# Three feed-forward tiles of one expert moved among the last attention tiles, with the expert weights taken in order of counts

## What was changed

- The groups of routing stay, but after the second (12 tiles) VectorE also ranks the experts by their counts so far, and finds the rows of three tiles of the sorted order: with 12 tiles routed, the leading expert has at least three full tiles. The three are gathered during the last attention tile.
- Weights are loaded in the order of those counts, by an address read from a register; the first units are split before the last attention steps end. RAW, the ring of raw weight units, has 3 buffers where it had 4.
- The three tiles (numbered 16 to 18 in the table BESIDE) are run in pieces between the stages of the chain of tiles 14 and 15, through one PSUM bank for their turns and the down product. The filler matmuls at those places are gone.
- The table for the other 16 sorted tiles is computed after the last routing, in another form. These 16 run as the 19 did. The last two experts' down weights are loaded once all scatters have landed.
- Buffers in SBUF are placed anew, since tiles of the feed-forward part now live beside attention's.

```diff
-SCATTER_EVERY = 3
+SCATTER_EVERY = [3, 2]
 REGION = TOKENS
-SLOTS = (EXP - 1) * REGION // P + SORTED
+SLOTS = EXP * REGION // P
 FILL = 8
+
+
+FIRST = 3
+SURE = 3
+REST = SORTED - FIRST
...
-BUSY = {("z_turn", 0, 0): 9, ("q_turn", 0, 0): 12, ("z_turn", 0, 1): 5, ("out_proj", 0, 15): 5, ("xo_turn", 0, 14): 10,
-        ("scores", 3, 15): 4, ("probs_turn", 0, 15): 11, ("probs_v", 0, 15): 3, ("xo_turn", 0, 15): 1, ("xattn_out", 0, 15): 1}
-BUSY_ROUTING = 22
-BUSY_RANKS = 12
+BUSY = {("z_turn", 0, 0): 9, ("q_turn", 0, 0): 12, ("z_turn", 0, 1): 5}
 BUSY_LAST = 20
 UNITS = 2 * EXP * CH
-EARLY = {0: None, 1: ("out_turn", 0), 2: ("out_turn", 1), 3: ("xa_norm", 0), 4: ("z2_norm", 0), 5: ("z2_turn", 0), 6: ("xq", 0),
-         7: ("probs_sum", 1), 8: ("probs_turn", 0), 9: ("probs_turn", 2), 10: ("probs_v", 0)}
-BESIDE_COUNT = 1
-EARLY_UNITS = len(EARLY)
-RAW = 4
+
+BESIDE = {
+    ("z2_turn", 0, 14): [("ff_turn", 0, 16), ("ff_norm", 1, 16), ("ff_stats", 2, 16)],
+    ("scores", 0, 14): [("weights_high", 3, 16)],
+    ("xq", 0, 15): [("weights_low", 3, 16), ("weights_high", 4, 16)],
+    ("probs_v", 0, 14): [("weights_low", 4, 16), ("weights_high", 5, 16), ("weights_low", 5, 16), ("ff_gate", 0, 16)],
+    ("scores", 0, 15): [("weights_high", 6, 16), ("weights_low", 6, 16), ("ff_gate", 1, 16), ("ff_value", 0, 16)],
+    ("scores", 1, 15): [("weights_high", 7, 16), ("ff_value", 1, 16), ("ff_hid", 0, 16), ("weights_low", 7, 16)],
+    ("scores", 2, 15): [("ff_hid", 1, 16), ("ff_turn", 1, 16), ("weights_high", 8, 16), ("ff_norm", 2, 16)],
+    ("scores", 3, 15): [("ff_down", 0, 16)],
+    ("probs_exp", 1, 15): [("ff_gate", 0, 17), ("ff_gate", 1, 17)],
+    ("logits", 2, 14): [("ff_value", 0, 17)],
+    ("logits", 3, 14): [("ff_value", 1, 17), ("ff_hid", 0, 17)],
+    ("probs_turn", 2, 15): [("weights_low", 8, 16), ("weights_high", 9, 16), ("weights_low", 9, 16), ("weights_high", 10, 16),
+        ("ff_hid", 1, 17)],
+    ("xo_turn", 0, 15): [("weights_low", 10, 16), ("ff_turn", 2, 16)],
+    ("logits", 0, 15): [("ff_down", 1, 16), ("ff_gate", 0, 18), ("ff_gate", 1, 18)],
+    ("logits", 3, 15): [("one_hot", 2, 15), ("ff_value", 0, 18), ("weights_high", 11, 16), ("ranks", 2, 15),
+        ("weights_low", 11, 16), ("weights_high", 12, 16), ("weights_low", 12, 16), ("ff_value", 1, 18), ("ff_hid", 0, 18),
+        ("ff_hid", 1, 18), ("table", 0, 15), ("scatter", 12, 15), ("scatter", 13, 15), ("scatter", 14, 15),
+        ("scatter", 15, 15), ("ff_gather", 3, 15), ("ff_gather", 4, 15), ("weights_high", 13, 16), ("weights_low", 13, 16),
+        ("weights_high", 14, 16), ("weights_low", 14, 16), ("weights_high", 15, 16), ("weights_low", 15, 16),
+        ("ff_down", 2, 16)],
+    ("probs_v", 0, 13): [("ff_stats", 1, 16)],
+}
+
+BEFORE = [("weights_high", 0, -7), ("weights_low", 0, -5), ("weights_high", 1, -4), ("weights_low", 1, -3), ("weights_high", 2, -2),
+          ("weights_low", 2, -1), ("ff_stats", 0, -3), ("ff_norm", 0, -1)]
+RAW = 3
 IDLE_POSITIONS = 8
...
+                if r == len(ROUTED) - 2:
+                    for n in range(3):
+                        at += 1
+                        put(at, "decide", n, t, order)
+                        load[at][0] += COST["decide"][0]
                 for n in range(ROUTED[r - 1] if r else 0, t + 1):
-                    at += SCATTER_EVERY
+                    at += SCATTER_EVERY[r]
                     put(at, "scatter", n, t, order)
-
+                if r == len(ROUTED) - 2:
+                    for n in range(FIRST):
+                        at += 1
+                        put(at, "ff_gather", n, t, order)
+
+    for name, n, at in BEFORE:
+        placed[last - 1 + at].append((TILES, len(placed[last - 1 + at]), name, n, TILES))
     here = []
     for entries in placed:
...
+            sp.wait_ge(perm_ready, 1)
+            expert = [sp.value_load(perm_i[0:1, q:q + 1], min_val=0, max_val=EXP - 1) for q in range(EXP)]
+
             def load_raw(n):
-                e, c, a = n // (2 * CH), n // 2 % CH, n % 2
+                q, c, a = n // (2 * CH), n // 2 % CH, n % 2
                 if n >= RAW:
                     sp.wait_ge(wlo_ready, n - RAW + 1)
-                sp.dma_start(raw[:, n % RAW, :], w_v[e, c * P:(c + 1) * P, a * HID:(a + 1) * HID])\
-                    .then_inc(raw_in[n % RAW], 16)
+                sp.dma_start(raw[:, n % RAW, :], w_v[bass.ds(expert[q], 1), c * P:(c + 1) * P, a * HID:(a + 1) * HID]
+                             .rearrange("e p n -> p (e n)")).then_inc(raw_in[n % RAW], 16)
+
+            def load_down(q):
+                sp.dma_start(wps[:, q], w_proj[bass.ds(expert[q], 1)].rearrange("e (c p) n -> p (e c) n", p=P))\
+                    .then_inc(ffn_w[q], 16)
+
+            sp.wait_ge(side_ready, job_count("qkv", NQ - 1, TILES - 1))
+            sp.wait_ge(s_ready, group_start[GROUPS * (TILES - 1)])
+            for n in range(RAW):
+                load_raw(n)
 
             sp.wait_ge(bd_ready, 2 * CH * BATCH)
             sp.wait_ge(side_ready, job_count("v_turn", 2, 1))
-            for n in range(RAW):
+            load_down(0)
+            load_raw(RAW)
+            load_down(1)
+            for n in range(RAW + 1, UNITS):
                 load_raw(n)
 
-            sp.wait_ge(side_ready, job_count("q_turn", 2, TILES - 1))
-            sp.wait_ge(v_ready, 2 * TILES)
-            for e in range(EXP):
-                sp.dma_start(wps[:, e], w_proj[e].rearrange("(c p) n -> p c n", p=P)).then_inc(ffn_w, 16)
-            for n in range(RAW, UNITS):
-                load_raw(n)
+            sp.wait_ge(scattered, 16 * TILES)
+            load_down(2)
+            load_down(3)
...
+                    elif name == "ff_gather" and part < FIRST:
+                        if part == 0:
+                            pool.wait_ge(first_ready, 1)
+                            pool.wait_ge(scattered, 16 * ROUTED[-2])
+                            pool.wait_ge(s_ready, group_start[GROUPS * (TILES - 1)])
+                        gather(part)
+                    elif name == "ff_gather":
+                        if part == FIRST:
+                            pool.wait_ge(rows_ready, 1)
+                            pool.wait_ge(scattered, 16 * TILES)
+                        gather(part)
+                    elif name == "ff_stats":
+                        root_of_rows(part)
+                    elif name == "ff_down":
+                        store(pool, part)
+
+
+            for n in range(FIRST, SORTED):
+
+                root_of_rows(n)
+                if FIRST + 2 <= n + 1 < SORTED:
                     gather(n + 1)
-                if n >= 3:
+                if n - 3 >= FIRST:
                     store(pool, n - 3)
...
+                if n < 4:
+                    act.wait_ge(side_ready, job_count("q_turn", 2, TILES - 1))
+                    act.wait_ge(side_ready, job_count("probs_v", 0, ORDER.index(TPB - 1)))
+                    act.wait_ge(v_ready, 2 * TILES)
                 elif n < 8:
                     act.wait_ge(pv_done, N_STEPS)
+                elif n < 9:
+                    act.wait_ge(side_ready, job_count("out_turn", 1, TILES - 1))
                 elif n < 11:
                     act.wait_ge(side_ready, job_count("out_proj", 0, TILES - 1))
                 elif n < 12:
+                    act.wait_ge(side_ready, job_count("xq", 0, TILES - 1))
+                    act.wait_ge(x1b_ready, TILES)
+                elif n < 13:
                     act.wait_ge(side_ready, job_count("probs_turn", 2, TILES - 1))
                     act.wait_ge(sm_ready, 2 * TILES)
                 elif n < 14:
                     act.wait_ge(side_ready, job_count("probs_v", 0, TILES - 1))
+                elif n < 15:
+                    act.wait_ge(side_ready, job_count("xattn_out", 0, TILES - 1))
                 else:
-                    act.wait_ge(side_ready, job_count("xattn_out", 0, TILES - 1))
-                    act.wait_ge(x1b_ready, TILES)
+                    act.wait_ge(logit_ready, TILES)
                 act.wait_ge(raw_in[n % RAW], 16 * (n // RAW + 1))
                 nc.scalar.copy(whl[:, n, 0, :], raw[:, n % RAW, :]).then_inc(whi_ready, 1)
+
+            def rows_high(n):
+
+                act.wait_ge(f_turn, n + 1)
+                if n >= 1:
+                    act.wait_ge(up_ready, 4 * n)
+                bank = S[2] if n < FIRST else W[0]
+                nc.scalar.copy(fzh[:].rearrange("p c n -> p (c n)"), bank[:, 0:DIM]).then_inc(fzh_ready, 1)
+
+            def gate_out(n, c):
+
+                act.wait_ge(up_ready, 4 * n + c + 1)
+                if n == 0:
+                    act.wait_ge(pl_ready, N_STEPS)
+                if n >= 2:
+                    act.wait_ge(h_turned, 2 * (n - 1))
+                nc.scalar.activation(gate[:, n % 2, c * 512:(c + 1) * 512], S[c][:], ACT.Silu).then_inc(gate_ready, 1)
+
+            def hidden_out(n, c):
+
+                act.wait_ge(h_turned, 2 * n + c + 1)
```

(226 more changed lines are left out.)

419 lines of the change are left out of this document (194 added, 225 removed).

## The program it belongs to

```python
def reference(x, ctx, ...):              # x: (2, 1024, 256), ctx: (2, 77, 256), float32
    x = x + attn(layernorm(x))           # causal, 16 heads of 64, one key/value head, l2-normed q and k, output layernorm
    x = x + xattn(layernorm(x), ctx)     # cross attention, 16 heads of 16, over 77 context rows
    z = layernorm(x)
    e = argmax(z @ w_router)             # 4 experts, one for each token
    gate, value = split(z @ w_v[e])      # 256 -> 2 * 1024
    return x + (silu(gate) * value) @ w_proj[e]     # 1024 -> 256
```

## Baseline

| stretch | TensorE | VectorE | ScalarE | granted clock | what runs |
|---|---|---|---|---|---|
| 700 to 710 | 8.78 | 8.06 | 4.69 | 1.00 | end of attention, chain of tiles 14 and 15 |
| 710 to 720 | 8.28 | 7.73 | 2.84 | 0.66 | chain |
| 720 to 730 | 6.99 | 6.62 | 3.75 | 1.00 | chain |
| 730 to 740 | 7.53 | 8.21 | 5.96 | 0.83 | chain |
| 740 to 750 | 8.20 | 7.31 | 4.56 | 1.00 | chain, router, ranks |
| 750 to 760 | 2.13 | 9.01 | 2.53 | 0.71 | ranks, table, low parts of weights, scatters |
| 760 to 770 | 8.74 | 2.74 | 0.37 | 0.78 | first gathers, filler, first sorted tile |
| 840 to 900 | 60.00 | 18.75 | 15.19 | 1.00 | sorted tiles |

### One profiled run, no edit

The page is one execution under the profiler, slowest core; times in us unless marked ns, Lnnn a source line. Parts: engine busy times, 40 slices in busy tenths (PEclk is TensorE's granted clock), DMA queues, the critical chain, the costliest instruction groups (busy, mean ns, idle before and its releaser), DMA issues.

```text
span 972.8 us, 14753 instructions
## 1 busy us (share of the span) xinstructions
PE 898.6 (92%) x4604; PEld 693.2 (71%) x4604; DVE 616.4 (63%) x1447; ACT 561.2 (58%) x1112; POOL 225.5 (23%) x239
## 2 busy tenths in 40 slices
PE   6698998989989989899999999999977699999996
PEld 5466766667767767677677677777676588888885
DVE  4667668677688587668786868787777433333321
ACT  2486777676678577568776867786624132222221
POOL 4112332210222023122031423103021312222221
PEclk9699999999999999999999999999989799999999
DMA  8910000011000000000000000500133000000000
GB/s 282 294 49 1 1 1 1 0 43 46 1 1 1 1 1 1 1 1 1 1 1 1 23 12 12 173 1 22 36 117 118 29 23 22 26 28 27 27 18 9
DMA packets 23337, 35.36 MB, mean 36 GB/s; under 512 B 1919, under 2 KB 19200, under 8 KB 23264
## 3 DMA queue, kind: packets, MB, share of 16 engines
q1 hardware_dynamic: 20256, 26.54, 9.0%
q0 software_dynamic: 2592, 6.71, 2.1%
q10 hardware_dynamic: 416, 1.18, 0.3%
HBM read 21.41 MB, written 13.41 MB: 36 GB/s over the span
## 4 chain that ended last, share of the span: by engine, by line
PE 78%; DVE 10%; issue 5%; ACT 5%; DMA 1%; POOL 0%; DVEq 0%; ACTq 0%; POOLq 0%
PE W L1529 7%; PE W L1386 7%; PE W L1418 6%; PE O L1327 6%; PE S L1309 6%; PE O L1324 6%; PE O L1325 6%; PE S L1506 6%; PE S L1308 6%; PE O L1506 5%; PE W L1460 4%; PE W L1440 3%; PE W L1448 2%; DVE pl L1054 2%; DVE qT L1106 2%
## 5 line engine op out<-in xcount | busy, mean ns | idle before, releaser
L1054 DVE TENSOR_TENSOR pl<-pr,ph 128x512 fp32r<-128x512 f32 x288 | 199.9, 695 | 65.7 <-ACT pr L817 58.5
L816 ACT ACTIVATE ph<-S 128x512 fp32r<-128x512 f32 x288 | 173.5, 602 | 107.4 <-PE S L1309 104.6
L817 ACT ACTIVATE pr<-S 128x512 f32<-128x512 f32 x288 | 172.7, 600 | 0.0
L1324 PE MATMUL O<-ph,vhi 128*65 128x512 f32 x288 | 143.4, 498 | 0.0
L1327 PE MATMUL O<-pl,vhi 128*65 128x512 f32 x288 | 115.3, 400 | 7.1 <-DVE pl L1054 7.1
L1309 PE MATMUL S<-qT,kT 128*128 128x512 f32 x288 | 114.8, 399 | 0.0
L1325 PE MATMUL O<-ph,vlo 128*65 128x512 f32 x288 | 114.2, 396 | 0.0
L1308 PE MATMUL S<-qT,kT 128*128 128x512 f32 x288 | 113.8, 395 | 0.0
L688 POOL TENSOR_TENSOR rs<-ri,half 128x1 f32<-128x1 f32 x48 | 41.7, 868 | 278.9 <-DVE ri L950 278.8
L925 ACT ACTIVATE gate<-S 128x512 f32<-128x512 f32 x38 | 20.6, 595 | 100.9 <-PE S L1506 100.9
L1386 PE MATMUL W<-wqkv,zT 128*128 128x384 f32 x192 | 72.9, 510 | 5.7 <-DVE qT L1106 3.1
(11 more groups left out here) (179 smaller groups left out, 1707.6 us busy)
## 6 DMA issues: line engine op xcount, KB each, us to landing
sorted_rows<-pad_row SPq DMA_DIRECT2D x8, 1028.0 KB, 14.0
raw<-in_w_v SPq DMA_DIRECT2D x16, 512.0 KB, 4.1
wps<-in_w_proj SPq DMA_DIRECT2D x4, 1024.0 KB, 10.0
wqkv<-in_wqkv_t ACTq DMA_DIRECT2D x1, 1152.0 KB, 6.9
wout<-in_wout_t SPq DMA_DIRECT2D x1, 1024.0 KB, 10.0
xall<-in_x SPq DMA_DIRECT2D x1, 1024.0 KB, 10.6
xall<-in_x SPq DMA_DIRECT2D x1, 768.0 KB, 8.0
wrb<-in_wr_t SPq DMA_DIRECT2D x1, 512.0 KB, 8.2
```

The lines of the kernel that those rows point to most:

```text
L816: nc.scalar.activation(ph[:, k % RING, :], S[k % AHEAD][:], ACT.Exp, scale=SIM_SCALE).then_inc(ph_ready, 1)
L817: nc.scalar.activation(pr[:, k % RING, :], S[k % AHEAD][:], ACT.Exp, scale=SIM_SCALE)\
L1054: nc.vector.tensor_tensor(pl[:, k % RING, :], pr[:, k % RING, :], ph[:, k % RING, :].bitcast(F32), ALU.subtract).then_inc(pl_ready, 1)
L1324: nc.tensor.matmul(o, vhi[:, vs, 0:DH + 1], ph[:, k % RING, :], start=j == 0, stop=False)
```

## On the chip

The edit saved 1.3% of the run time.

The changed kernel took 963.23 us (median of 4 runs, 962.21 to 964.18) against 974.68 us for the kernel before in the same comparison: a ratio of 0.9874, 95% interval 0.9848 to 0.9900; the medians are 11.4 us apart. The profiled execution's span is 962.3 us (972.8 us before). The forecast was 955 us, 946 to 966.

What follows compares the result with a forecast made beforehand. The prediction took TensorE to bound the sorted tiles and a latency chain of tiles 14 and 15 the stretch before them: 974.5 - 30.4 + 9 + 2 = 955 us, range 946 to 966.

Steps and rivals of the forecast that it cites:

- The main cause of the gain: Sorted stage, bound by TensorE: three tiles leave it, 3 x 10.14 = 30.4 us less.
- The step that was mis-sized: Before the sorted tiles: 9 us more for the chain, 1 us for ranking the experts, 1 us for late down weights.
- the chain of the last tiles: Tiles 14 and 15: pieces ahead in in-order queues add 9 us; first sorted tile starts near 777 instead of 768 us.
- ranking the experts amid attention: At tile 12, amid attention: about thirty tiny VectorE operations may cost 1 us.
- late down weights: Down weights that load late may cost 1 us.
- TensorE has room: Stretch of 65 us before the sorted tiles: moved work costs about 30 us, against 26.5 us filler and some 19 idle.
- the 4.64 us that stood behind the table: VectorE before the sorted stage: two or three weight units of 1.2 us move ahead, out of these 4.64 us.
- The strongest way to the other side: Pieces wait for weights or the single PSUM bank heading TensorE's queue; chain stretches over 30 us, giving 977 us; slower: chance 0.03.

## Afterwards

### Why the prediction was right in direction and 8 us too low

**The main cause of the gain.** Three of 19 sorted tiles left a stage in which TensorE is busy without a break at about 10.1 us a tile. The stage shrank from 204.7 to 173.7 us, 31.0 us; the prediction had put 30.4 us on it, three times 10.14, which held; the small rest is pace, 10.05 us a tile now and 10.13 before. The stage started 20.5 us later, at 788.6 instead of 768.1 us, and 31.0 - 20.5 = 10.5 us is what the span lost (the medians differ by 11.4 us).

**The step that was mis-sized** is the delay of the start. The prediction put 11 us on it: 9 us more for the chain of the last tiles, because in-order queues put pieces of the moved tiles ahead of chain work, 1 us for ranking the experts amid attention and 1 us for late down weights. It was 20.5 us, and every one of the three was too small: attention ended 4.6 us later, the chain from there to the positions of the last rows took 12.1 us more, and from the positions to the first product it was 3.7 us more. The mechanism given for the chain was right; the 9 us for it rested on the argument that TensorE has room. The room was there: in the stretch from 710 to 720 us TensorE was even emptier than before the change (4.16 us busy against 8.28), while from 740 to 750 us it was full. Busy time said nothing of where the pieces could stand.

**The largest term of the delay is the pieces amid the chain of tile 15.** From the turn of z2 to the values of cross attention this tile needed 17.3 us before and 29.6 us after, with two moved tiles' up products and one down product in between. With the three tiles' pieces put behind the chain it needed 19.9 us, so the pieces cost 9.7 us of the 12.4 (perhaps more, since the clock was lower without them). With the pieces in place but 12.4 us of their products in this stretch left out it still needed 26.7 us. So less product work does not shorten the chain much, for two reasons. TensorE works off its products in order, and in that run it stood before a turn of the hidden rows until VectorE had multiplied (2.71 us) and before the next tile's turn until ScalarE had copied (1.39 us), with the scores of the chain behind it; its idle gaps in the stretch grew from 2.7 to 8.1 us. Part of the first wait is VectorE's own queue, where low parts of weights stood ahead of the multiplication. And TensorE's granted clock fell, to 0.66 from 740 to 750 us where the full pieces had 1.00; the work left in the stretch took 4.1 us longer. Taking out most of the products gave back 2.9 us, taking out the pieces whole gave back 9.7; how the 9.7 us divide between products and hand-offs at a full clock was not separated. Leaving out three loads of an activation table, 1.28 us each, shortened the stretch by 1.1 us and the kernel by nothing that can be told. The Trainium skill, "ScalarE: Activation LUTs", section "What ACT_TABLE_LOAD costs", states 1,283 ns for the load and a drain of about 1,380 ns beside it; the load agrees with the trace, the drain does not show there: ScalarE's copy ended at 737.32, the load ran from 737.34 to 738.62 and the exponential began at 738.63 us. How the remaining 2.7 us of the 12.4 divide between the splits of weights on VectorE and the clock was not separated either.

**A term was missing: the gather collided with down weights.** The prediction allowed 1 us for late down weights and did not ask what else moves when they load. Their 2 MB start when all scatters have landed, the moment at which the first gather starts too, and the gather of the first sorted rows took 8.3 us instead of 3.6. With the load held back until two gathers had landed it took 3.3 us, the first product came 4.9 us earlier, TensorE met it at a granted clock of 1.00 instead of 0.77, which was worth another 1.7 us in the first twelve products, and the kernel took 957.48 us with a ratio of 0.9832 (0.9804 to 0.9860) to the kernel before, where the changed kernel has 0.9874 (0.9848 to 0.9900). The intervals overlap a little; the trace is what makes this term certain. That the gather goes through GpSimd's queue and the weights through SyncE's did not keep them apart; by the Trainium skill, "DMA: Bandwidth & Descriptors", section "Issuing engines are not separate DMA queues", transfers of all issuing engines run on the same 16 DMA engines and interleave, and the trace agrees: the DMA engines' share was 0.78 from 776 to 786 us, against 0.40 with the load held back.

**The cost inside attention was larger than said, but it moved little.** The prediction gave 1 us to the ranking of the experts amid attention. The last low part of attention ended 4.6 us later in the profiled execution, and 2.3 to 4.8 us later in the five that share the code. It was not the placement that the ranking brings: with the chain placed as if the ranking cost nothing the end stayed at 698.2 us. The first three weight splits, which the change moved beside the last steps, cost 2.2 us of it: with them moved behind the last step attention ended at 693.90 us, where an execution that had reached the last steps at the same time (within 0.1 us) ended it at 696.06 with the splits in place. What the rest is stays open; some of it is the spread from one execution to the next. The kernel got no faster by moving the splits (963.11 us, ratio 0.9865, 0.9844 to 0.9885), because they then stood, 3.50 us in one block, before the chain on the same engine, and z2's turn of tile 15 came at 721.44 us, as it had (721.35) in that execution with the splits in place.

**Weight units did not move out of the way of the table.** The prediction took two or three low parts out of the 4.64 us that stood behind the table. In the kernel after, three still stand behind it (3.50 us), and two more (2.35 us) between the positions and the table, where none stood before.

**The strongest way to the other side** was said to be a chain stretched by more than 30 us through waits at the head of TensorE's queue. In the changed kernel the start moved by 20.5 us and not by 30. The waits were real, though, and in another order of work they get there: with the three tiles in one row behind the chain they took 42.6 us where 31 were expected, 6.4 us of it idle gaps around the single bank and some 4 us a lower clock; the sorted stage started 39.4 us later than before the change, and the kernel took 981.58 us, slower than before the change (ratio 1.0067, 1.0040 to 1.0094). That the tiles stand amid the chain is worth some 18 us against this order (981.6 against 963.2 us, in two comparisons whose kernel before took 976.1 and 974.7 us).

In sum: 31.0 us gained; about 3.7 us lost up to z2's turn of tile 15, known only to some 2.5 us, with the early splits' 2.2 us in it wherever they stand; 12.4 us in the middle of the chain, 9.7 of them shown by moving the pieces out; 0.7 us to the last positions; 3.7 us in the start of the sorted stage. Without the collision that start would have been 1.3 us faster than before: 16.3 us from positions to first product with the load held back, 17.6 us before the change. The filler right before the first tile accounts for that: the same 40 matmuls took 4.70 us instead of 6.66, and still waited for low parts of weights on VectorE, here through the third moved tile's sum.

### What to carry to other kernels

When independent work is to fill the gaps of a latency-bound chain, cost it by its hand-offs too and not by its busy time alone: each point at which a filler piece waits for another engine holds up the chain's next step behind it in an in-order queue. Put the piece's consumer late enough that its input is there, and look for gaps that stay empty. And look at what a changed order lets start at the same moment: a bulk load released by the same event as a small gather on the critical path belongs behind that gather.

### What the runs showed of the hardware

- The granted clock of TensorE followed the work that filled the chain. In the stretch from 740 to 750 us it was 1.00 (2.4 GHz) with the full pieces, 0.66 with thinned ones and 0.50 (1.2 GHz) with none, where TensorE had been busy only 3.12 us of the ten before. At 0.50 the values of cross attention took 4.48 us instead of 2.32. Useful pieces did the filler's job here, and thinning them gave back part of what it saved.
- Idle time before the sorted stage cost twice. TensorE stood 4.56 us for the gather, the clock from 780 to 790 us was 0.77, and the first twelve products took 4.71 us; with the gather in time the clock was 1.00 and they took 3.02.
- A small indirect gather (128 rows) went from 3.3 to 8.3 us when 2 MB of ordinary loads had started beside it.
